# Masking attention on VectorE in five of eight slots, norms applied on ScalarE, and new ends

## The chip, the cores and the metric

The kernel runs on one core of a Trainium2 chip, as one program. TensorE is called PE in the rows (its weight loads PEld), VectorE DVE, ScalarE ACT, GpSimd POOL, and SyncE, which here only issues transfers, SP. The metric is the device time of one execution in microseconds, as the median of several runs.

## The reference, cut to what matters

Sixteen graphs of 512 nodes with 128 features go through four layers, each followed by a norm of the sum with its input. All layers use one matrix `adj` of zeros and ones.

```python
allowed = (adj > 0) | (jnp.swapaxes(adj, 1, 2) > 0) | eye          # layer 0
scores = jnp.einsum('bhqd,bhkd->bhqk', q * scale, k)               # 8 heads of 16
scores = jnp.where(allowed[:, None], scores, -jnp.inf)
attn = jax.nn.softmax(scores, axis=-1)
ctx = jnp.einsum('bhqk,bhkd->bhqd', attn, v)
...
x = _layernorm(x + attn_out, ln1_g, ln1_b)
ff = jax.nn.relu(x @ W1.T + b1) @ W2.T + b2
x = _layernorm(x + ff, ln2_g, ln2_b)
...
x = _layernorm(x + L0(x, adj))     # dense attention over allowed pairs, above
x = _layernorm(x + L1(x, adj))     # attention with one head, leaky scores, over edges
x = _layernorm(x + L2(x, adj))     # sums over neighbours for each of four relation codes
x = _layernorm(x + L3(x, adj))     # two convolutions with degree and elu
```

That makes six norms for a graph.

## The kernel before

Each graph is one slot of a pipeline. In the slot of graph g, PE works on four graphs at once: `next` projects q, k and v of graph g+1, `attn` does layer 0's attention of graph g, `mid` the rest of layer 0 and layer 1 of graph g-1, and `late` layers 2 and 3 of graph g-2. What each engine does, and in which order, is written out by hand: `PE_ORDER`, `ACT_ORDER`, `DVE_ORDER`, `POOL_ORDER` and `SP_ORDER` are lists of pieces (role.what.number) that repeat for slots 3 to 14, and `..._RAMP` and `..._DRAIN` are the lists for the slots ahead of and behind these. Each engine takes its list strictly in order, and semaphores join the lists. So a piece that waits holds up everything behind it on its engine.

Attention of one graph has these pieces. An S step is the product of queries and keys for one head and 128 queries into one of three PSUM banks (`ring`); VectorE then adds `barred` (0 for an allowed pair, -1e30 for another) and takes the row's maximum in one operation (line 1047). After 16 S steps an M step turns the maxima, ScalarE negates them into `shift`, and a transfer puts them into a row of `q_pack`, so that the second product has the maximum taken off already. A T step (lines 678 and 680) is that second product, keys by queries, followed by a product of the identity with `barred` into the same bank, which adds the mask; ScalarE takes the exponential into `probs` (line 889). Four T steps, one for each head of a group, are one of eight slots of `probs`, of which four are held at a time; a V step (line 695) then multiplies the slot by the values. T step n belongs to slot n // 4, so T.16 to T.31 are slots 4 to 7.

```python
nc.tensor.matmul(bank_of(g, "T", n)[:, :], ident16[:, :], barred[p][:, kt, :], start=False,
                 stop=True).then_inc(shifted, 1)
```

A norm is `stats` and `moments` on VectorE, `rstd` on GpSimd (lines 1255 and 1260), and `apply` on VectorE again (line 1070, four operations of 128x128 with the mean and the factor read per partition). `mid` has four norms (0 to 3), `late` two. Piece `resid.3` (line 1116) adds the sums of layer 1's attention (`gat_sum`, line 765) to its input; from it `apply.3` makes layer 2's input, `high` and `low` split that into `part_hi` and `part_lo`, and `agg` (line 783) sums them over neighbours on PE.

At the start SP loads weights, the first graph's transposed input (`x_turned<-xT`) and small columns of biases (`cols`). q and k are projected through one bank one after the other, each is split into a high and a low part, these go out to DRAM (`bounce`) and come back by heads into `q_pack` and `k_pack`. The first S step waits for that.

## Time and profile before

| what | value |
|---|---|
| median of 3 runs | 1245.96 us (1245.01 to 1255.81) |
| the profiled execution, its time | 1244.27 us |
| its span, first to last instruction | 1242.3 us |
| mean granted clock of PE | 0.967 |
| PE, DVE, ACT, POOL busy, share of the span | 94%, 74%, 56%, 24% |
| slot of graph 0, from its first S step | 47.5 us |
| twelve slots in the steady part | 847.6 us |

A row of the profile gives the line of the kernel, the engine and the operation, and then what it writes and reads by the program's names, with buffer numbers left out. A group of instructions shows its busy time, the mean duration of one in ns, and the idle time of its engine just ahead of them with what ended that. The granted clock is a share of 2.4 GHz; its two levels are 1.2 and 2.4 GHz, so that a mean of 0.66 is a mix of both. Matmuls overlap and their ends are modelled, so a PE that shows as busy throughout may still hold short waits.

### The profile page before, as it was taken

How to read it: one execution, taken by the hardware profiler on the slowest of the kernel's cores; microseconds unless marked ns; L12 is line 12 of the kernel's file. 1: busy time of each engine (PE TensorE's matmuls, PEld its weight loads, DVE VectorE, ACT ScalarE, POOL GpSimd, SP SyncE). 2: the span in 40 equal slices, each digit the busy share in tenths (PEclk: the TensorE clock that was granted, in tenths of full speed). 3: DMA queues.
4: the chain of work that ended last, by engine and by line, in shares of the span. 5: the costliest groups of instructions: out<-in, count | busy, mean ns of one | idle time of the engine just before them, and what ended most of it. 6: DMA issues, size and time to landing. Idle time of an engine off the chain costs nothing. (4 is left out here: it accounts for less than half of the span.)

```text
span 1242.3 us, 20372 instructions
## 1 busy us (share of the span) xinstructions
PE 1172.5 (94%) x6790; PEld 730.7 (59%) x6790; DVE 918.8 (74%) x3018; ACT 699.6 (56%) x1412; POOL 293.4 (24%) x346
## 2 busy tenths in 40 slices
PE   2889999999999999999999999999999999999664
PEld 1445565766666565665666576656656576655442
DVE  2767487878869697887969697896969697885533
ACT  1245557484746657474756748473755747474511
POOL 3012130304132140314123140313113131313110
PEclk8699999999999999999999999999999999999866
DMA  8551614325070613416070532507071442200000
GB/s 208 122 77 18 127 36 85 77 57 90 29 134 18 119 44 73 90 43 103 18 144 19 94 69 61 100 30 119 18 122 41 80 84 51 53 1 10 1 9 9
DMA packets 42920, 83.38 MB, mean 67 GB/s; under 512 B 7104, under 2 KB 7744, under 8 KB 42688
## 3 DMA queue, kind: packets, MB, share of 16 engines
q1 hardware_dynamic: 38208, 65.31, 25.6%
q0 software_dynamic: 4608, 16.78, 8.1%
q8 instruction: 54, 0.88, 0.3%
q14 instruction: 50, 0.41, 0.1%
HBM read 77.60 MB, written 20.97 MB: 79 GB/s over the span
## 5 line engine op out<-in xcount | busy, mean ns | idle before, releaser
L1047 DVE CUSTOM_DVE_ANT_0 ring<-ring,barred 128x512 f32<-128x512 f32 x512 | 346.2, 705 | 27.6 <-PE ring L662 27.1
L889 ACT ACTIVATE probs<-ring 128x512 f32<-128x512 f32 x512 | 278.0, 596 | 117.9 <-PE ring L680 115.3
L662 PE MATMUL ring<-k_pack,q_pack 65*128 65x512 f32 x512 | 248.7, 535 | 14.6 <-DMA k_pack<-bounce 11.6
L678 PE MATMUL ring<-q_pack,k_pack 66*128 66x512 f32 x512 | 240.0, 508 | 0.7 <-DVE maxima L1047 0.5
L680 PE MATMUL ring<-barred,ident 128*128 128x512 bf16 x512 | 200.6, 392 | 0.0
L1255 POOL TENSOR_TENSOR spread_mid<-moments_mid,eps_tile 128x4 f32<-128x4 f32 x64 | 20.4, 319 | 605.5 <-DVE moments_mid L1065 605.5
L662 PEld LDWEIGHTS ring<-k_pack,q_pack 65*128 65x128 f32 x512 | 97.8, 197 | 75.3 <-issue 34.9
L695 PE MATMUL C_bank<-probs,values 128*32 128x512 f32 x1024 | 123.1, 598 | 0.2 <-ACT probs L889 0.2
L678 PEld LDWEIGHTS ring<-q_pack,k_pack 66*128 66x128 f32 x512 | 99.4, 194 | 27.2 <-ACT probs L889 11.8
L960 ACT ACTIVATE agg_T<-B_bank 128x512 f32<-128x512 f32 x64 | 38.2, 596 | 133.1 <-PE B_bank L783 133.1
L680 PEld LDWEIGHTS ring<-barred,ident 128*128 128x128 bf16 x512 | 49.8, 97 | 105.7 <-issue 89.6
L783 PE MATMUL B_bank<-is_rel,part_hi 128*128 128x512 f16 x256 | 99.7, 390 | 8.8 <-DVE part_lo L1121 8.2
L783 PE MATMUL B_bank<-is_rel,part_lo 128*128 128x512 f16 x256 | 99.1, 387 | 0.0
L1116 DVE SCALAR_TENSOR_TENSOR resid_mid<-A_pair,gat_inv,x_bo_y 128x128 f32<-128x128 f32 x64 | 18.0, 344 | 103.2 <-PE A_pair L765 103.2
L1047 DVE DVE_READ_ACCUMULATOR2_ANT maxima<- 128x1 f32 x512 | 72.8, 142 | 0.0
L792 PEld LDWEIGHTS B_bank<-wts,agg_T 128*128 128x128 f32 x512 | 66.6, 194 | 9.9 <-issue 6.5
L765 PEld LDWEIGHTS A_pair<-h_ext,big_a 128*128 128x128 f32 x512 | 69.0, 199 | 2.6 <-ACT big_a L933 1.2
L640 PE MATMUL B_bank<-wts,late_T 128*128 128x128 f32 x512 | 67.8, 282 | 3.0 <-ACT late_T L966 3.0
L640 PEld LDWEIGHTS B_bank<-wts,late_T 128*128 128x128 f32 x512 | 64.9, 196 | 9.3 <-issue 6.1
L765 PE MATMUL A_pair<-h_ext,big_a 128*128 128x128 f32 x512 | 69.0, 282 | 0.7 <-ACT big_a L933 0.7
L792 PE MATMUL B_bank<-wts,agg_T 128*128 128x128 f32 x512 | 68.0, 277 | 0.0
L1260 POOL TENSOR_TENSOR rstd_mid<-spread_mid,half_tile 128x4 f32<-128x4 f32 x64 | 65.0, 1016 | 5.0
(140 smaller groups left out, 2054.0 us busy)
## 6 DMA issues: line engine op xcount, KB each, us to landing
q_pack<-bounce SPq DMA_DIRECT2D x128, 128.0 KB, 3.9
k_pack<-bounce SPq DMA_DIRECT2D x128, 128.0 KB, 5.6
codes<-adj POOLq DMA_DIRECT2D x16, 512.0 KB, 7.4
codesT<-adjT POOLq DMA_DIRECT2D x16, 512.0 KB, 5.3
x_turned<-xT SPq DMA_DIRECT2D x16, 256.0 KB, 3.1
bounce<-q_hi SPq DMA_DIRECT2D x16, 256.0 KB, 2.3
bounce<-q_lo SPq DMA_DIRECT2D x16, 256.0 KB, 2.4
bounce<-k_hi SPq DMA_DIRECT2D x16, 256.0 KB, 3.1
```

The source lines that it names most:

```text
L640: last = nc.tensor.matmul(nat(dst)[:, t, :], srcT[:, t * P:(t + 1) * P], wt, start=True, stop=True)
L662: nc.tensor.matmul(bank_of(g, "S", n)[:, :], q_pack[0:ONE_ROW + 1, h, t * P:(t + 1) * P], k_pack[0:ONE_ROW + 1, h, :], start=True, stop=Tr ...
L678: nc.tensor.matmul(bank_of(g, "T", n)[:, :], k_pack[:, h, kt * P:(kt + 1) * P], q_pack[:, h, :], start=True, stop=False)
L680: nc.tensor.matmul(bank_of(g, "T", n)[:, :], ident16[:, :], barred[p][:, kt, :], start=False, stop=True).then_inc(shifted, 1)
L695: last = nc.tensor.matmul(C_bank[j * SLOT:(j + 1) * SLOT, :], values[p][:, kt, grp * GROUP + j, :], probs[n % 4][:, j, :], start=(kt == 0) ...
L765: last = nc.tensor.matmul(nat(A[0])[:, n, :], big_a[:, jt, n * P:(n + 1) * P], h_ext[:, jt, 0:DIM], start=(jt == 0), stop=(jt == TILES - 1))
L783: last = nc.tensor.matmul(B[0], part[:, mt, :], is_rel[r % 2][:, mt, :], start=(mt == 0 and k == 0), stop=(mt == TILES - 1 and k == 1))
L792: last = nc.tensor.matmul(nat(B[1])[:, t, :], agg_T[n % 2][:, t * P:(t + 1) * P], w("rel", (RELATION[n] - 1) * P, RELATION[n] * P), start= ...
L889: nc.scalar.activation(probs[slot % 4][:, j, :], bank_of(g, "T", n)[:, :], ACT.Exp, scale=SCALE).then_inc(exped, 1)
L960: nc.scalar.activation(agg_T[n % 2][:, :], B[0], ACT.Copy, scale=1.0 / UP).then_inc(agg_in, 1)
L1047: nc.vector.tensor_tensor_reduce(out=bank, in0=bank, in1=barred[p][:, n % TILES, :], scale=1.0, scalar=-3e38, op0=ALU.add, op1=ALU.max, ac ...
L1260: nc.gpsimd.tensor_tensor(rstd[role][:, :], spread[role][:, :], half_tile[:, :], ALU.pow).then_inc(rstd_ready[role], 1)
```

## The change

**The mask.** In slots 1, 3, 4, 5 and 7 (`MASKED`) PE leaves the identity product out. Once the slot's four exponentials are there, VectorE sets those of pairs that are not allowed to 0 in one operation on 128x2048: `barred` holds -2^100 or 0, it adds 2^100, and takes the smaller of that and the exponential. V waits for this operation, and the next-but-one graph's `barred` too.

**The norms.** `apply` moves to ScalarE, as factor times input plus `offset`. The offset is minus the mean times the factor: VectorE makes `minus_mean` behind `moments`, and GpSimd the product behind `rstd`.

**The start.** `cols` is loaded first; identity comes with the first weights; the other weights and `rows` are loaded behind the second packing, and what is computed from them moves into graph 0's slot. q, k and v of graph 0 get a bank each. Weights are ordered so that `q_pack` and `k_pack` fill with two transfers each where it were four, and k's first ones go through ScalarE's queue. The loads of the next graphs' codes wait for score products. ScalarE does an exponential of nothing first, and PE runs 6 + 14 + 10 products on data that nobody reads (`WARM_UP`).

**The end.** In front of five pieces of the last two slots PE runs 15, 5, 30, 22 and 9 such products (`BUSY`).

All tables are written anew.

```diff
+BUSY = {('late', 'turn_h1', 0, 14): 15, ('mid', 'gat_turn', 0, 15): 5, ('late', 'agg', 0, 15): 30, ('late', 'turn_y3', 0, 15): 22, ('late', 'turn_h1', 0, 15): 9}
+WARM_UP = (6, 14, 10)
...
+MASKED = (1, 3, 4, 5, 7)
...
 DVE_ORDER = order("""
...
+    late.rel_mask.0 late.rel_mask.1 attn.no_edge.0@1 late.pre.1@3 mid.gat_inv.0@2 attn.mask.3@1 late.elu.1@3
+    late.resid.1@3 late.stats.1@3 attn.mask.4@1 attn.mask.5@1 mid.resid.3@2 mid.stats.3@2 mid.moments.3@2
...
+        def fill_pack(eng, p, group, which):
+
+            heads = slice(group * GROUP, (group + 1) * GROUP)
+            for half in range(2):
+                if which == "q":
+                    dst, src = q_pack, bounce_q[p]
+                else:
+                    dst, src = k_pack, bounce_k[p][half:half + 2]
+                eng.dma_start(dst[half * 2 * HEAD:(half + 1) * 2 * HEAD, heads, :].bitcast(F32),
+                              src.rearrange("b (d h) n -> (b d) h n", h=HEADS)[:, heads, :]).then_inc(packed[group], 16)
...
+        def proj_bank(g, n):
+
+            return (C_bank[:, :], B[0], B[1])[n] if first(g) else C_bank[:, :]
...
+                    fill_pack(sp, p, n, "q")
+                    if not first(g) or n > 0:
+                        fill_pack(sp, p, n, "k")
+                    if first(g) and n > 0:
+                        sp.dma_start(wts[:, early:], weights[:, early:]).then_inc(weights_in, 16)
+                        sp.dma_start(rows[:, :, :].rearrange("p a b -> p (a b)"),
+                                     vec_rows.partition_broadcast(P)).then_inc(rows_in, 16)
...
+            def keep_busy(src, count):
+                for _ in range(count):
+                    nc.tensor.matmul(ring[0][:, :], src[:, 0:P], src[:, 0:NODES], start=True, stop=True)
...
+                    if slot in MASKED:
+                        nc.tensor.matmul(bank_of(g, "T", n)[:, :], k_pack[:, h, kt * P:(kt + 1) * P], q_pack[:, h, :],
+                                         start=True, stop=True).then_inc(shifted, 1)
...
+                    if n in MASKED:
+                        pe.wait_ge(masked, g * len(MASKED) + (MASKED.index(n) + 1))
+                    else:
+                        pe.wait_ge(exped, g * SCORE_TILES + GROUP * (n + 1))
...
+            pe.wait_ge(warm_in, 1)
+            keep_busy(probs[3][:, 0, :].bitcast(BF16), WARM_UP[0])
+            pe.wait_ge(qkv_in, 32)
+            for n in range(3):
+                project(0, n)
+            pe.wait_ge(dve_consts, 2)
+            keep_busy(probs[3][:, 0, :].bitcast(BF16), WARM_UP[1])
+            pe.wait_ge(bounced, 64)
+            keep_busy(probs[3][:, 0, :].bitcast(BF16), WARM_UP[2])
             steps(pe, PE_PROGRAM, piece)
...
+                if what == "apply":
+                    per, src, dst = len(RESULT[role]), SOURCE[role], RESULT[role][n]
+                    act.wait_ge(offset_ready[role], g * per + (n + 1))
+                    for t in range(TILES):
+                        last = nc.scalar.activation(dst[:, t, :], src[:, t, :], ACT.Identity,
+                                                    bias=offset[role][:, t:t + 1], scale=rstd[role][:, t:t + 1])
+                    last.then_inc(normed[role], 1)
...
+                if what == "mask":
+                    kt = n % TILES
+                    dve.wait_ge(exped, g * SCORE_TILES + GROUP * (n + 1))
+                    nc.vector.scalar_tensor_tensor(
+                        probs[n % 4][:, :, :], barred[p][:, kt:kt + 1, :].broadcast_to((P, GROUP, NODES)), -NEVER,
+                        probs[n % 4][:, :, :], ALU.add, ALU.min).then_inc(masked, 1)
...
+                    alone(dve, aggregated[role], g * per + (k + 1))
+                    nc.vector.tensor_scalar(minus_mean[role][:, :].rearrange("p (t o) -> p t o", o=1),
+                                            moments[role][:, :, 0:1], -1.0, None, ALU.mult
+                                            ).then_inc(moments_ready[role], 1)
...
+                    pool.wait_ge(rstd_ready[role], g * per + (n + 1))
+                    pool.wait_ge(moments_ready[role], g * per + (n + 1))
+                    nc.gpsimd.tensor_tensor(offset[role][:, :], minus_mean[role][:, :], rstd[role][:, :],
+                                            ALU.mult).then_inc(offset_ready[role], 1)
```

PE at the end of a steady slot, before: the last two T steps (a product on `q_pack` and one on `ident` each), then four V steps (`C_bank<-probs`), and the next graph's S steps.

```order
L678 MATMUL ring<-q_pack,k_pack 128x512
L680 MATMUL ring<-barred,ident 128x512
L678 MATMUL ring<-q_pack,k_pack 128x512
L680 MATMUL ring<-barred,ident 128x512
L695 MATMUL C_bank<-probs,values 32x512 x16
L662 MATMUL ring<-k_pack,q_pack 128x512 x3
L783 MATMUL B_bank<-is_rel,part_hi 128x512
```

And after, from the last T step of slot 6, which keeps its identity product:

```order
L738 MATMUL ring<-q_pack,k_pack 128x512
L740 MATMUL ring<-barred,ident 128x512
L735 MATMUL ring<-q_pack,k_pack 128x512 x4
L758 MATMUL C_bank<-probs,values 32x512 x12
L716 MATMUL ring<-k_pack,q_pack 128x512 x2
L758 MATMUL C_bank<-probs,values 32x512 x4
L716 MATMUL ring<-k_pack,q_pack 128x512 x3
L775 MATMUL A_pair<-wts,ctx_T 128x128 x8
L849 MATMUL B_bank<-is_rel,part_hi 128x512
```

Slot 7's four products stand alone (line 735), its V step has moved behind two S steps of the next graph, and the first `agg` product behind three more and `turn_ctx`.

DVE around `resid.3` (on `gat_inv`), before:

```order
L1184 TENSOR_TENSOR resid_late<-act_out,y 128x512
L1060 BN_STATS stats_late<-resid_late 128x6 x4
L1139 TENSOR_SCALAR codes<-codes 128x2048
L1116 SCALAR_TENSOR_TENSOR resid_mid<-A_pair,gat_inv,x_bo_y 128x128 x4
L1060 BN_STATS stats_mid<-resid_mid 128x6 x4
L1065 BN_AGGR moments_mid<-stats_mid 128x2 x4
L1031 TENSOR_TENSOR barred<-barred,not_self 128x128 x4
L1014 TENSOR_SCALAR no_edge<-codes 128x2048
L1070 TENSOR_SCALAR x_y<-resid_mid,moments_mid,rstd_mid 128x128 x4
```

And after:

```order
L1138 SCALAR_TENSOR_TENSOR probs<-barred,probs 128x2048
L1260 SCALAR_TENSOR_TENSOR act_out<-act_out,pre 128x512
L1272 TENSOR_TENSOR resid_late<-act_out,y 128x512
L1148 BN_STATS stats_late<-resid_late 128x6 x4
L1138 SCALAR_TENSOR_TENSOR probs<-barred,probs 128x2048 x2
L1202 SCALAR_TENSOR_TENSOR resid_mid<-A_pair,gat_inv,x_bo_y 128x128 x4
L1148 BN_STATS stats_mid<-resid_mid 128x6 x4
L1153 BN_AGGR moments_mid<-stats_mid 128x2 x4
L1156 TENSOR_SCALAR minus_mean_mid<-moments_mid 128x4
L1138 SCALAR_TENSOR_TENSOR probs<-barred,probs 128x2048
```

Three masks (line 1138) stand ahead of `resid.3` and one behind its moments; the apply is gone from here, and the preparations of `barred` and `codes` have moved into the next slot's score steps.

SP at the start, before:

```order
L578 DMA wts<-weights 128x384
L579 DMA x_turned<-xT 128x512
L580 DMA cols<-vec_cols 128x18
L581 DMA rows<-vec_rows 128x1152
L583 DMA wts<-weights 128x2560
L601 DMA bounce<-q_hi 128x512
L601 DMA bounce<-q_lo 128x512
L601 DMA bounce<-k_hi 128x512
L601 DMA bounce<-k_lo 128x512
L609 DMA q_pack<-bounce 16x4x512 x4
L609 DMA k_pack<-bounce 16x4x512 x4
```

And after, where the first `k_pack` copies are not here but on ScalarE's queue:

```order
L609 DMA cols<-vec_cols 128x18
L610 DMA wts<-weights 128x512
L611 DMA x_turned<-xT 128x512
L629 DMA bounce_q<-q_hi 128x512
L636 DMA bounce_q<-q_lo 128x512
L631 DMA bounce_k<-k_hi 128x2x512
L638 DMA bounce_k<-k_lo 128x512
L567 DMA q_pack<-bounce_q 32x2048 x2
L621 DMA x_nat<-x 128x512
L625 DMA x_turned<-xT 128x512
```

`cols` has moved ahead, and the large loads behind the packing.

## Rows read from the trace of the kernel before

**Rows 1.** The page: busy time of an engine, and the clock in 40 slices.

```profile
PE 1172.5 (94%) x6790; PEld 730.7 (59%) x6790; DVE 918.8 (74%) x3018; ACT 699.6 (56%) x1412; POOL 293.4 (24%) x346
PEclk8699999999999999999999999999999999999866
```

**Rows 2.** Stages: length, busy PE, PEld, DVE, ACT, POOL; clock, DMA share, GB/s.

```profile
0.00:32.90 32.90, 7.33 (x19) 4.13 (x19) 7.65 (x19) 3.79 (x7) 11.95 (x16) 0.87 0.85 210
32.90:80.40 47.50, 45.91 (x174) 21.34 (x174) 30.09 (x77) 20.30 (x38) 3.01 (x2) 0.80 0.54 109
...
215.20:1062.80 847.60, 846.03 (x5091) 534.62 (x5088) 681.76 (x2258) 520.61 (x1056) 214.56 (x253) 1.00 0.37 71
...
1174.90:1210.00 35.10, 25.01 (x112) 17.57 (x112) 12.28 (x41) 7.97 (x17) 3.64 (x5) 0.66 0.02 8
1210.00:1242.30 32.30, 15.27 (x60) 9.11 (x60) 12.21 (x40) 7.10 (x14) 2.42 (x4) 0.70 0.02 9
```

**Rows 3.** The timeline of PE: start, length, instruction, in two stretches.

```profile
602.36 0.58 PE L678 MATMUL ring<-q_pack,k_pack 66*128 66x512 f32 x1
...
602.82 0.58 PE L678 MATMUL ring<-q_pack,k_pack 66*128 66x512 f32 x1
...
1131.56 0.39 PE L783 MATMUL B_bank<-is_rel,part_hi 128*128 128x512 f16 x1
1131.78 0.38 PE L783 MATMUL B_bank<-is_rel,part_lo 128*128 128x512 f16 x1
```

**Rows 4.** DVE's groups from 215.2 to 1062.8: busy, mean ns, idle before.

```profile
L1070 DVE TENSOR_SCALAR z_mid<-resid_mid,moments_mid,rstd_mid 128x128 f32<-128x128 f32 x96 | 26.7, 343 | 0.0
...
L1172 DVE SCALAR_TENSOR_TENSOR act_out<-act_out,pre 128x512 f32<-128x512 f32 x24 | 16.6, 691 | 10.7 <-ACT act_out L971 10.7
...
L1021 DVE TENSOR_TENSOR barred<-codes,codesT 128x2048 bf16<-128x2048 bf16 x12 | 14.6, 1215 | 0.0
L1116 DVE SCALAR_TENSOR_TENSOR resid_mid<-A_pair,gat_inv,x_bo_y 128x128 f32<-128x128 f32 x48 | 13.5, 344 | 74.6 <-PE A_pair L765 74.6
L1070 DVE TENSOR_SCALAR x_y<-resid_mid,moments_mid,rstd_mid 128x128 f32<-128x128 f32 x48 | 13.4, 343 | 11.7 <-POOL rstd_mid L1260 11.7
...
L1154 DVE TENSOR_SCALAR deg_inv<-degree 128x4 f32<-128x4 f32 x12 | 2.0, 163 | 0.0
```

**Rows 5.** Groups of ACT (the first: from 0 to 33 us) and of POOL.

```profile
L994 ACT ACTIVATE gat_ext<-wts 128x128 f32<-128x128 f32 x1 | 0.3, 301 | 0.0
...
L902 ACT ACTIVATE mid_T<-A_pair,cols 128x512 f32<-128x512 f32 x12 | 9.3, 777 | 15.4 <-PE A_pair L635 15.4
...
L1255 POOL TENSOR_TENSOR spread_late<-moments_late,eps_tile 128x4 f32<-128x4 f32 x24 | 4.8, 200 | 56.4 <-DVE moments_late L1065 56.4
```

**Rows 6.** The timeline of the start, and the landing of xT's transfers.

```profile
9.43 2.08 PE L648 MATMUL C_bank<-x_turned,wts 128*128 128x512 f32 x2 [9.43 <-DMA cols<-vec_cols]
...
14.52 2.08 PE L651 MATMUL C_bank<-x_turned,wts 128*128 128x512 f32 x2 [3.01 <-DVE q_lo L1037]
...
18.13 0.32 SPq L601 DMA_DIRECT2D bounce<-k_lo  x1
...
20.25 1.73 SPq L609 DMA_DIRECT2D q_pack<-bounce  x4
...
32.87 1.62 PE L662 MATMUL ring<-k_pack,q_pack 65*128 65x512 f32 x3 [11.56 <-DMA k_pack<-bounce]
...
DMA to landing us min/median/max: 2.7/7.2/11.7
```

**Rows 7.** The timeline where DVE and POOL work at once.

```profile
281.75 0.60 DVE L1031 TENSOR_TENSOR barred<-barred,not_self 128x128 bf16<-128x128 bf16 x4
281.91 1.09 POOL L1255 TENSOR_TENSOR spread_mid<-moments_mid,eps_tile 128x4 f32<-128x4 f32 x1 [27.84 <-DVE moments_mid L1065]
...
1129.61 1.28 POOL L1288 TENSOR_TENSOR y_rest<-x_y,rows 128x512 f32<-128x512 f32 x1 [1.23 <-DVE x_y L1070]
1130.23 1.21 DVE L1121 SCALAR_TENSOR_TENSOR part_lo<-x_y,part_hi 128x512 f16<-128x512 f32 x1 [0.70 <-ACT part_hi L939]
```

More of the change, by code:

```diff
@@ L235 @@
+    mid.gat_exp.1@15 mid.gat_exp.2@15 mid.gat_exp.3@15 late.elu.1@14 mid.gat_turn.0@15 mid.gat_turn.1@15
+    mid.gat_turn.2@15 mid.gat_turn.3@15 mid.apply.3@15 mid.high.0@15 late.agg.0@15 late.apply.1@14 late.agg.1@15
+    late.agg.2@15 late.agg.3@15 late.degree.0@15 late.apply.0@15 late.high.0@15 late.y3.0@15 late.near.0@15
+    late.elu.0@15 late.part.0@15 late.part.1@15 late.h1.0@15 late.near.1@15 late.elu.1@15 late.apply.1@15
 """)
@@ L263 @@
[L263 to L265 removed]
+    attn.S.23@0 attn.S.24@0 attn.S.25@0 attn.mask.1@0 attn.S.26@0 attn.S.27@0 attn.S.28@0 attn.S.29@0 attn.S.30@0
+    attn.S.31@0 attn.mask.3@0 attn.mask.4@0 next.barred.1@1 attn.no_edge.0@0 attn.mask.5@0 late.rel_mask.1@0
+    attn.mask.7@0 next.barred.2@1 attn.S.0@1 attn.S.1@1 attn.S.2@1 mid.ctx.0@0 attn.S.3@1 attn.S.4@1 attn.S.5@1
```

534 lines of the change are left out of this document (279 added, 255 removed).

## The prediction

> **What bounds the kernel now.** I read the page first, then the stages, then each engine's groups in the steady stretch, then the two ends in order of time. On the page TensorE (PE) is busy 94% of the span and VectorE (DVE) 74%, and the clock row is full except near the start and in the last slices [rows 1]. The stages say where the time is: 12 graphs take 847.6 us from one graph's first score product to the same product 12 graphs later (384 score products in the window, 32 each), so 70.6 us a graph, with PE busy 846.0, DVE 681.8 and ScalarE (ACT) 520.6 of it [rows 2]. That is PE-bound in the steady part, with DVE second at 56.8 us a graph. Busy PE is not PE at its peak, since ends of products are modelled, but with no gap in it a product taken out should shorten the period until another engine takes over. The ends are different: in the last 67 us PE works 40 us at a mean clock of 0.66 to 0.70, waiting for chains through the other engines [rows 2].
>
> **What a masked slot takes from PE.** A T step is a product for the scores and one of the identity with barred. Two T steps in a row start 0.46 us apart (602.36, 602.82); 512 columns alone take 0.22 us (1131.56, 1131.78) [rows 3]. So the identity product is worth 0.22 to 0.24 us. Twenty of 32 T steps lose it: 20 x 0.23 = 4.6 us a graph. If PE stays the bound, the period is 66.0 us.
>
> **What DVE gets.** Five masks of 128x2048 a graph. None is in the trace. The nearest rows: an f32 operation of the same form on 128x512 takes 0.691 us, and a bf16 one on 128x2048, at two elements for the time of one, 1.215 us [rows 4]. Four of the first is 2.76 us, the upper end. From the second, 2048 elements at half its pace with the same fixed part (0.691 = c + 512e, 1.215 = c + 1024e, so e = 1.02 ns and c = 0.17 us) give 0.17 + 2048 x 1.02 ns = 2.26 us, and that is what I take, since both rows lie on that line; the lower end is 2.1 us, without the fixed part. 5 x 2.26 = 11.3 us. The applies go: z_mid 26.7 us for two of the six norms, the other four groups 13.3 to 13.4 each, 80.1 us in 12 graphs, 6.7 us a graph [rows 4]. Six minus_mean operations come, at the 0.163 us of the other 128x4 ones [rows 4], and each waits for its aggregates, which I put at half as much again: 1.4 us. DVE goes from 56.8 to 56.8 - 6.7 + 1.4 + 11.3 = 62.8 us. That fits under 66.0, with 3.2 us left, where it had 13.8.
>
> So the question is which of DVE's waits remain. The longest, 74.6 us in 12 graphs (6.2 each), is in front of resid.3, for the attention sums of the middle role [rows 4]; three of the masks now stand exactly ahead of it, so it is filled. Of the 7.6 us left, 11.7 / 12 = 1.0 stands in front of an apply and goes with it; the rest is many small ones, as 10.7 / 12 = 0.9 for the elu's exponential [rows 4]. If all the remaining 6.6 stayed, DVE would need 62.8 + 6.6 = 69.4 us and the change would buy 1.2 us a graph. Most of these are waits for PE's own results, and they shrink when DVE, not PE, arrives late. I take 66.8 us, nearer to PE's end than to DVE's: **-3.8 us a graph**, bounds -4.6 and -1.2.
>
> **ACT and GpSimd (POOL).** An apply is now four ACT operations of 128x128. A copy of that size took 0.30 us, and an operation with bias and scale read per partition 0.777 on four times the columns [rows 5]: the apply lies between, nearer the first, which has its size; I take 0.43. 24 x 0.43 = 10.3 us on 520.6 / 12 = 43.4. ACT at 54 of 66.8 us is covered in total, not everywhere: exps of the last slots, turns and apply.3 stand together. POOL's extra product on 128x4 costs 0.20 us [rows 5], six a graph. The path of a norm grows by 0.27 us for that with its hand-over, and by 4 x (0.43 - 26.7 / 96) = 0.6 for the apply, together 0.9 us; in the steady part the next graph's scores hide it, in the end nothing does.
>
> **The start.** Now q's projection starts at 9.43, k's at 14.52, k_lo is sent at 18.13, packing begins at 20.25 and the first score product runs at 32.87 [rows 6]. An xT landed 2.7 us after its issue at best, 7.2 in the middle [rows 6]; cols, for which the projection waits, came third and is now first, so I put the projection at 5.0. k no longer waits for q_lo: two projections of 2.08 us, then the 1.5 us that k took from its product's end (16.60) to the sending of k_lo, is 5.7 us against 8.7. Sending and landing stay 2.1 us: 5.0 + 5.7 + 2.1 = 12.8. Packing took 12.6 us, with eight copies issued at 0.43 us each [rows 6] and the next graph's loads among them; four copies on two queues with those loads held back I put at 7.5. Bounds: 10.0 (only the 2.6 us of issuing saved) and 5.0 (1 MB at the 210 GB/s of that stretch [rows 2]). First product at 20.3: **-12.5 us**, bounds -6 and -17. Graph 0's own slot is 47.5 us at a mean clock of 0.80 [rows 2]; that is half the clock in 40% of it, 19 us. With the clock up before it DVE's maxima still pace the first scores, so I take only 2.8 of these 19 us back, and half of PE's 4.6 us, the masks taking the rest: **-5**, bounds 0 and -8.
>
> **The end.** A mean clock of 0.66 over 35.1 us and of 0.70 over 32.3 us [rows 2] means half the clock in 68% and 60% of the time. If PE's 25.0 and 15.3 busy us fall evenly, 17.0 + 9.2 = 26.2 us of products ran at half the clock and would take 13.1 us less. The dummies (15, 5, 30, 22, 9) at 0.22 to 0.43 us stand where PE waits anyway, and that gap is their cover, so they cost nothing; where it is short they delay what follows: 30 at half the clock are 12.9 us. Six norms on the path cost 6 x 0.9 = 5.4. **-7.7 us**, bounds -14 and +4.
>
> **Sum.** The profiled execution has a span of 1242.3 us and took 1244.27, 1.7 us below the median of 1245.96. Start -12.5, graph 0 -5, graph 1 -3.4, thirteen steady periods -49.4, graph 15's slot -3.6, end -7.7: -81.6. 1244.3 - 81.6 + 1.7 = **1164 us**.
>
> **Rivals.**
> First, DVE becomes the bound with its waits: the queue is in order, and each mask waits for four exps behind which the next score maxima stand, whose banks PE needs. With the 6.6 us kept, 15 slots save 1.2 us instead of 3.8: 1164 + 39 = 1203 us. For it: 62.8 us is 94% of the period, and the period has three engines above 80%. Against: the masks lie where DVE idles. Chance 0.15.
>
> Second, VectorE and POOL hold each other up. When DVE's masking of barred and its next operation run, POOL's sum of 128x4, 0.20 us long elsewhere [rows 5], takes 1.09 at 281.91; when POOL's y_rest runs, DVE's part_lo, of a form that takes 0.69 [rows 4], takes 1.21 at 1130.23 [rows 7]. A mask is 2.26 us of such work, and mask.7 starts right behind moments.3, whose rstd and offset POOL then has to compute for apply.3, high, low and the next aggregates. If each graph loses 2 us there, 15 x 2 = 30: 1194 us. Chance 0.15. The Trainium skill (SBUF — State Buffer, Who interferes with whom) says that a VectorE instruction with two SBUF inputs contends with a GpSimd instruction that reads SBUF, and that the one that issues first holds the port for the whole instruction; by that rule the two rows are one lock and this rival is the case. Against a large price: POOL is busy 214.6 of 847.6 us [rows 2].
>
> Third, the ends don't do what they should: copies take as long since the bytes are the same, and the clock still falls. Then of 12.5 + 5 + 7.7 only 2 us stay: 1187 us. Chance 0.12.
>
> Fourth, slower: the masks fill nothing. If each V waits for exps, then its mask, then frees the exps' buffers, the three run one after another, DVE's idle 13.8 us stays and its 6.0 us are added to the period: 15 x 6.0 = 90, less 25.2 at the ends: 1245.96 + 65 = 1311 us. It decides from a period of 70.6 + 25.2 / 15 = 72.3 us on, that is when more than 9.5 of the 13.8 idle us stay. The filled 6.2 us speak against it. Chance 0.04.
>
> **How the numbers follow.** My forecast has 0.54, the rivals 0.15, 0.15, 0.12 and 0.04. The first three all end faster by over 1% (below 1233.5), which is about what a measurement of this kernel can tell from no change. Faster 0.93, same 0.03, slower 0.04. The range starts where the period is 66.2 us (-9), the start -15 (-2.5) and graph 0 and the end together 12 us better: 1140. It reaches up over the second and third rival and stops short of the first at its full price: 1198.
>
> **What would show it.** In the new profile: score products of one graph 66 to 67.5 us behind those of the graph before; DVE busy near 62.8 us a graph and little idle in front of resid.3; masks at 2.2 to 2.3 us; the first score product near 20 us; a clock of 1.0 from there to nearly the end; and the end, from the sum of the last attention on, near 60 us where the last two stretches have 67.4 [rows 2]. I am wrong if a mask takes over 2.8 us, if DVE waits in front of the masks, or if PE waits for part_lo or for the masks by more than 1 us a graph.

## The result

The changed kernel takes 1259.34 us (median of 20 runs, 1251.62 to 1265.69 without one disturbed run), the kernel before 1246.24 in the same series (1238.69 to 1255.95). The ratio is 1.0096, 95% interval 1.0071 to 1.0121: **1% slower**, where 1164 us was forecast. The profiled run took 1257.14 us with a span of 1255.3.

The page of the changed kernel, busy time of two engines and the clock, answers to [rows 1]:

```profile
PE 1162.2 (93%) x6581; PEld 708.4 (56%) x6581; DVE 1019.7 (81%) x2811; ACT 842.8 (67%) x1797; POOL 326.8 (26%) x442
...
PEclk7768999999999999999999999999999999999999
```

The clock is up in the last slices, as intended, and lower than before in the first four. The stages of the changed kernel (columns as in [rows 2]; the cuts are at the first score product of graphs 0, 1, 3 and 15 and at three points of the end):

```profile
0.00:25.40 25.40, 12.86 (x42) 5.09 (x42) 7.73 (x18) 3.46 (x5) 8.66 (x11) 0.85 0.75 179
25.40:89.90 64.50, 51.65 (x152) 22.46 (x153) 39.35 (x81) 21.33 (x41) 5.08 (x7) 0.64 0.55 136
227.20:1073.40 846.20, 819.13 (x4853) 512.70 (x4849) 755.14 (x2100) 626.54 (x1344) 237.87 (x324) 1.00 0.32 76
1149.40:1187.00 37.60, 31.82 (x185) 20.21 (x182) 16.14 (x55) 19.87 (x42) 14.43 (x19) 0.98 0.02 8
1187.00:1222.70 35.70, 29.34 (x159) 17.85 (x160) 13.16 (x44) 15.91 (x35) 4.49 (x7) 0.95 0.02 8
1222.70:1255.30 32.60, 18.56 (x108) 10.96 (x106) 11.67 (x37) 12.24 (x26) 2.82 (x6) 0.92 0.02 8
```

Laid beside [rows 2], the 13.0 us of longer span fall into five pieces, cut at the same products in both traces:

| piece | before | after | difference | forecast |
|---|---|---|---|---|
| start to the first score | 32.9 | 25.4 | -7.5 | -12.5 |
| from there to the first score of graph 2 (graphs 0 and 1) | 111.6 | 129.4 | +17.8 | -8.4 |
| from there to the first score of graph 15 (13 steps) | 918.3 | 918.6 | +0.3 | -49.4 |
| from there to the first relation sum of graph 14 | 68.7 | 76.0 | +7.3 | -3.6 |
| from there to the end | 110.8 | 105.9 | -4.9 | -7.7 |

The steady step is 846.2 / 12 = 70.5 us, as before (70.6). It repeats: this trace and those of three runs below that change only the start give 70.50 to 70.53. PE is no longer busy without a gap, 819.1 of 846.2, and VectorE has 755.1 / 12 = 62.9 us, 0.1 from the forecast. Four groups of VectorE in that stretch answer to [rows 4] (busy, mean ns, idle time before them), three of ScalarE and two of GpSimd to [rows 5]:

```profile
L1138 DVE SCALAR_TENSOR_TENSOR probs<-barred,probs 128x2048 f32<-128x2048 bf16 x61 | 138.4, 2285 | 6.7 <-ACT probs L957 5.7
L1202 DVE SCALAR_TENSOR_TENSOR resid_mid<-A_pair,gat_inv,x_bo_y 128x128 f32<-128x128 f32 x48 | 13.5, 342 | 0.0
L1156 DVE TENSOR_SCALAR minus_mean_mid<-moments_mid 128x4 f32<-128x4 f32 x48 | 8.3, 173 | 7.1
L1207 DVE SCALAR_TENSOR_TENSOR part_lo<-x_y,part_hi 128x512 f16<-128x512 f32 x12 | 8.3, 692 | 13.6 <-ACT part_hi L1015 13.6
...
L969 ACT ACTIVATE z_mid<-resid_mid,offset_mid,rstd_mid 128x128 f32<-128x128 f32 x96 | 39.3, 483 | 0.2 <-POOL offset_mid L1355 0.2
L969 ACT ACTIVATE x_bo_y<-resid_mid,offset_mid,rstd_mid 128x128 f32<-128x128 f32 x48 | 19.8, 482 | 0.5 <-POOL offset_mid L1355 0.5
L969 ACT ACTIVATE x_y<-resid_mid,offset_mid,rstd_mid 128x128 f32<-128x128 f32 x48 | 19.8, 482 | 31.2 <-POOL offset_mid L1355 31.2
...
L1355 POOL TENSOR_TENSOR offset_mid<-minus_mean_mid,rstd_mid 128x4 f32<-128x4 f32 x48 | 21.7, 452 | 3.8
L1355 POOL TENSOR_TENSOR offset_late<-minus_mean_late,rstd_late 128x4 f32<-128x4 f32 x24 | 4.8, 199 | 1.9
```

A mask takes 2.285 us (forecast 2.26), the 74.6 us of idle time in front of resid.3 are gone, and the apply's operation takes 0.48 us. One norm stands out, the one behind resid.3 (x_y): ScalarE waits 31.2 us in front of it for its offset, and the mean offset of the middle role is 452 ns where that of the late role is 199. The timeline of the changed kernel around that norm of one graph shows what holds it (start, length, engine, line; it answers to [rows 7]):

```profile
364.28 0.87 DVE L1148 BATCH_NORM_STATS2 stats_mid<-resid_mid 128x6 f32<-128x128 f32 x4
365.30 0.38 DVE L1153 BATCH_NORM_AGGREGATE moments_mid<-stats_mid 128x2 f32<-128x6 f32 x4
...
366.03 1.01 POOL L1351 TENSOR_TENSOR rstd_mid<-spread_mid,half_tile 128x4 f32<-128x4 f32 x1
366.10 2.29 DVE L1138 SCALAR_TENSOR_TENSOR probs<-barred,probs 128x2048 f32<-128x2048 bf16 x1
367.12 1.33 POOL L1355 TENSOR_TENSOR offset_mid<-minus_mean_mid,rstd_mid 128x4 f32<-128x4 f32 x1
...
368.48 1.65 ACT L969 ACTIVATE x_y<-resid_mid,offset_mid,rstd_mid 128x128 f32<-128x128 f32 x4 [2.42 <-POOL offset_mid L1355]
370.16 0.63 ACT L1015 ACTIVATE part_hi<-x_y 128x512 f16<-128x512 f32 x1
370.70 0.58 ACT L963 ACTIVATE ctx_T<-C_bank 128x512 f32<-128x512 f32 x1
...
371.33 0.87 PE L775 MATMUL A_pair<-wts,ctx_T 128*128 128x128 f32 x6 [0.91 <-ACT ctx_T L963]
```

The offset starts while the mask of slot 7 runs and ends at 368.45, when the mask does (366.10 + 2.29 = 368.39): 1.33 us for an operation of 0.20. Behind it on ScalarE stand the apply, part_hi and ctx_T, and PE waits for ctx_T, in all twelve graphs (us in total, times, the longest):

```profile
PE A_pair L775 <- ACT ctx_T L963: 13.1, 12, 2.0
```

In nine of the twelve graphs the offset is held so, and ends 0.05 or 0.06 us behind the mask. In the other three the mask starts 0.03 or 0.04 us ahead of rstd, and rstd takes 3.12 us in place of 1.01:

```profile
436.41 2.29 DVE L1138 SCALAR_TENSOR_TENSOR probs<-barred,probs 128x2048 f32<-128x2048 bf16 x1
436.45 3.12 POOL L1351 TENSOR_TENSOR rstd_mid<-spread_mid,half_tile 128x4 f32<-128x4 f32 x1
```

The steps that follow two of these, from the first scores of graphs 6 and 10, take 71.2 and 72.6 us; the other ten take 70.0 to 70.5. The Trainium skill (SBUF — State Buffer, Who interferes with whom) says that a VectorE instruction with two SBUF inputs contends with a GpSimd instruction that reads SBUF, and that the order of issue decides which of the two is blocked. The trace agrees where the mask is first. Where GpSimd is first it shows no hold: rstd starts 0.07 us ahead of the mask at 366.03, and that mask takes 2.29 us like the others.

Now the start. The timeline of SyncE in graph 0, then a row of GpSimd's, then PE's timeline, then the line on landings from the view of the tile `shift`:

```profile
63.30 0.34 SPq L621 DMA_DIRECT2D x_nat<-x  x1
63.69 0.43 SPq L625 DMA_DIRECT2D x_turned<-xT  x1
64.17 0.52 SPq L652 DMA_DIRECT2D q_pack<-shift  x1
```

```profile
60.18 0.45 POOL L1361 TENSOR_TENSOR ff_bias<-rows 128x128 f32<-128x128 f32 x1 [32.35 <-DVE rows L1281]
```

```profile
61.27 1.92 PE L758 MATMUL C_bank<-probs,values 128*32 128x512 f32 x16
73.14 1.22 PE L735 MATMUL ring<-q_pack,k_pack 66*128 66x512 f32 x2 [9.95 <-DMA q_pack<-shift]
```

```profile
DMA to landing us min/median/max: 1.9/5.4/8.9
```

The second shift goes out behind graph 1's x, which waits until GpSimd has read graph 0's, up to 63.2 us. GpSimd had waited 32.35 us for VectorE's operation on `rows`, which stands among graph 0's score maxima in VectorE's order and runs at 59.75. The shift lands 8.9 us after its issue; PE waits 9.95 us for it, and the clock of the stretch is 0.64.

### The profile page after: what moved, and what is told of

The parts are those of the page before. It is cut to its first block, busy times and chain, and to the rows that moved or that the text cites. A ratio compares the mean times of both kernels' runs of the same rounds, so it can differ in the third digit from the quotient of the medians.

```text
span 1255.3 us, 20308 instructions
## 1 busy us (share of the span) xinstructions
PE 1162.2 (93%) x6581; PEld 708.4 (56%) x6581; DVE 1019.7 (81%) x2811; ACT 842.8 (67%) x1797; POOL 326.8 (26%) x442
## 4 chain that ended last, share of the span: by engine, by line
PE 47%; DVE 24%; ACT 14%; issue 7%; POOL 4%; DMA 2%; SPq 0%; DVEq 0%; ACTq 0%; POOLq 0%
PE B_bank L849 9%; DVE probs L1138 6%; PE ring L716 6%; PE A_pair L797 5%; PE A_pair L791 4%; PE B_bank L858 4%; DVE ring L1131 4%; ACT big_b L1005 3%; ACT probs L957 2%; DVE stats_mid L1148 2%; DVE big_b L1187 2%; POOL rstd_mid L1351 2%; PE B_bank L871 2%; ACT x_y L969 2%; ACT big_b L999 2%
## 5 line engine op out<-in xcount | busy, mean ns | idle before, releaser
L1138 DVE SCALAR_TENSOR_TENSOR probs<-barred,probs 128x2048 f32<-128x2048 bf16 x80 | 182.4, 2295 | 26.8 <-ACT probs L957 25.6
L1346 POOL TENSOR_TENSOR spread_mid<-moments_mid,eps_tile 128x4 f32<-128x4 f32 x64 | 13.0, 202 | 630.7 <-DVE moments_mid L1153 630.5
L735 PE MATMUL ring<-q_pack,k_pack 66*128 66x512 f32 x320 | 136.6, 478 | 17.8 <-DMA q_pack<-shift 10.4
L758 PE MATMUL C_bank<-probs,values 128*32 128x512 f32 x1024 | 130.7, 618 | 3.3 <-DVE probs L1138 2.8
L738 PE MATMUL ring<-q_pack,k_pack 66*128 66x512 f32 x192 | 91.9, 499 | 1.0 <-DVE maxima L1131 0.5
L735 PEld LDWEIGHTS ring<-q_pack,k_pack 66*128 66x128 f32 x320 | 58.4, 197 | 60.3 <-ACT probs L957 28.1
L740 PE MATMUL ring<-barred,ident 128*128 128x512 bf16 x192 | 77.4, 403 | 0.0
L831 PEld LDWEIGHTS A_pair<-h_ext,big_a 128*128 128x128 f32 x512 | 65.4, 192 | 14.8 <-issue 8.4
L1351 POOL TENSOR_TENSOR rstd_mid<-spread_mid,half_tile 128x4 f32<-128x4 f32 x64 | 72.2, 1129 | 5.0
L858 PEld LDWEIGHTS B_bank<-wts,agg_T 128*128 128x128 f32 x512 | 63.7, 192 | 5.6 <-ACT agg_T L1036 2.9
L858 PE MATMUL B_bank<-wts,agg_T 128*128 128x128 f32 x512 | 65.0, 275 | 0.0
```

Of the source, the lines that this page charges most:

```text
L735: nc.tensor.matmul(bank_of(g, "T", n)[:, :], k_pack[:, h, kt * P:(kt + 1) * P], q_pack[:, h, :], start=True, stop=True).then_inc(shifted, 1)
L738: nc.tensor.matmul(bank_of(g, "T", n)[:, :], k_pack[:, h, kt * P:(kt + 1) * P], q_pack[:, h, :], start=True, stop=False)
L758: last = nc.tensor.matmul(C_bank[j * SLOT:(j + 1) * SLOT, :], values[p][:, kt, grp * GROUP + j, :], probs[n % 4][:, j, :], start=(kt == 0) ...
L831: last = nc.tensor.matmul(nat(A[0])[:, n, :], big_a[:, jt, n * P:(n + 1) * P], h_ext[:, jt, 0:DIM], start=(jt == 0), stop=(jt == TILES - 1))
L858: last = nc.tensor.matmul(nat(B[1])[:, t, :], agg_T[n % 2][:, t * P:(t + 1) * P], w("rel", (RELATION[n] - 1) * P, RELATION[n] * P), start= ...
L1138: nc.vector.scalar_tensor_tensor(probs[n % 4][:, :, :], barred[p][:, kt:kt + 1, :].broadcast_to((P, GROUP, NODES)), -NEVER, probs[n % 4][: ...
```

## The experiments

Theories: **A**, VectorE's queue of 62.9 us and its waits is the new bound; **B**, the mask of slot 7 holds up GpSimd's offset and through it PE; **C**, the applies on ScalarE make the loop longer; **P**, PE's work is the bound and an identity product costs its full price; **O**, PE's pieces in the new order take longer; **D**, the start loses to shared transfers and SyncE's order, or to the half clock. "Step" is the mean of 12 graphs from graph 3 to graph 15. All runs change the kernel after; ratios are to the kernel before, measured beside each.

**Masks cut short, no masks, three masks.**

```
- probs[n % 4][:, :, :], barred[...].broadcast_to((P, GROUP, NODES))      # thin: 0:32 of each head's columns, most of the mask left out
- MASKED = (1, 3, 4, 5, 7)
+ MASKED = ()          # the second run; (1, 3, 7) in the third
```

> The changed kernel with each of the five mask instructions cut from 512 to 32 columns per head, at the same place in VectorE's order; most of the masking is left out, so the output is not the reference's. Theory A (VectorE's queue is the new bound: 63.0 us of work and 7.4 us of waits that it cannot fill make the 70.4 us step): work falls by about 5 x 2.0 = 10 us, the step falls to what PE's 68.1 us of work allows, 67 to 68.5 us, and the time to 1215 to 1235 us. Rival C (the norms' applies on ScalarE with their offset on GpSimd make the loop long, the masks do not): the step stays at 70 us or above and the time within 1 percent of the changed kernel's.

> The changed kernel with no slot masked by VectorE: the identity product is back in all eight slots, everything else as in the change. VectorE has 51.5 us of work, PE 20 x 0.23 us more, about 72 us with the gaps that it has now. Theory A: PE bounds again, the step is that of the kernel before, 70.0 to 70.9 us, so the time moves by under 5 us. Rival C: the step is 71.5 us or more, because the longer norms lie in the loop whoever masks, and the time is 15 us or more above the changed kernel's.

> The changed kernel with three masked slots (1, 3, 7) instead of five; the two masks that stand straight ahead of the third attention residual are gone and their slots have PE's product again. VectorE 63.0 - 2 x 2.29 = 58.4 us of work, PE 68.1 + 8 x 0.23 = 69.9 us with its gaps, less what of the 2.3 us of gaps VectorE made. Theory A: the step falls to 67.5 to 69.0 us, 1222 to 1242 us in all. Theory P (PE bounds the changed kernel, as predicted): the step grows to 71 us or more. Rival C: no change beyond 0.5 us a step.

The steady stretch, from graph 3 to graph 15, with thin masks, with none and with three (columns as in [rows 2]):

```profile
231.40:1058.80 827.40, 813.29 (x4816) 511.45 (x4848) 641.90 (x2099) 625.16 (x1346) 223.20 (x324) 1.00 0.32 77
```

```profile
231.40:1092.70 861.30, 859.74 (x5032) 529.87 (x5088) 628.73 (x2039) 631.97 (x1345) 224.35 (x324) 1.00 0.31 74
```

```profile
234.00:1094.30 860.30, 834.76 (x4901) 518.14 (x4945) 703.03 (x2076) 629.35 (x1344) 237.48 (x325) 1.00 0.31 75
```

Steps of 68.95, 71.78 and 71.69 us; 1238.3 us (ratio 0.9916, 0.9886 to 0.9946), 1278.2 (1.0221, 1.0167 to 1.0275) and 1276.1 (1.0217, 1.0156 to 1.0278). The first step lies just above the 67 to 68.5 us that A expected and well below C's 70. Three things follow. Twenty identity products are worth 71.78 - 68.95 = 2.8 us, 0.14 each on average, not 0.23. Without masks PE is busy throughout, at a step 1.15 us above that of [rows 2]; C had named so long a step and put it down to the applies, which the cut applies below decide. And A falls: with VectorE at 703.0 / 12 = 58.6 us the step is longer than with 62.9. P named a step above 71 us for three masks, and it came; but 12 x 0.14 = 1.7 us should have come off 71.78, and 0.1 did. The mean offset of the middle role is 493 ns there, against 218 with thin masks and 247 with none. B fits: with five masks it costs 70.52 - 68.95 = 1.57 us a step, with three 1.6 at the mean price of an identity product, or 1.1 at the prices of slots 1, 3 and 7 themselves, which are given further down.

**Slot 7.** First its mask moved behind the next graph's first two maxima, then its slot unmasked.

```
- mid.moments.3@2 attn.mask.7@1 attn.S.0 attn.S.1 mid.low.0@2
+ mid.moments.3@2 attn.S.0 attn.S.1 attn.mask.7@1 mid.low.0@2

- MASKED = (1, 3, 4, 5, 7)
+ MASKED = (1, 3, 4, 5)
```

> The changed kernel with the mask of slot 7 moved behind the first two maxima of the next graph, out of the place behind the third norm's moments. Theory B (GpSimd's offset of that norm is held up by the mask: 0.41 us on average, 1.3 us for this one, against 0.21): the mean offset falls to 0.20 to 0.25 us, and the step by 1.0 to 1.5 us to 69.0 to 69.4, 1238 to 1247 us in all. Rival A (VectorE's 63 us of work are the bound, wherever they stand): the step stays at 70.2 us or more. A second way to no gain: the product of slot 7 with the values then waits for the mask on PE, and a gap before it takes the place of the one before the turn of the contexts.

> The changed kernel with slot 7 unmasked: four masks (1, 3, 4, 5), none behind the third norm's moments; PE has four identity products more, 0.145 us each by the runs with thin and with no masks (71.8 - 68.9 over 20), 0.6 us. Theory B: the offset falls to 0.21 us, the step is that of thin masks plus 0.6 us, 69.3 to 69.8 us, 1243 to 1252 us in all. Rival A: VectorE's work falls by 2.3 us, and the step with it, to 68.1 us, 1230 us in all. Rival P: the step grows to 71 us.

Moved: the offset is back at 217 ns, but the step is 75.9 us and the time 1324.4 (1.0613, 1.0539 to 1.0688). PE now waits 45.2 us in 12 graphs, 3.8 each, 3.6 of it for the mask in front of slot 7's product with the values, and its clock in that stretch is 0.95: the second way to no gain, and worse than none. Unmasked: step 69.36, 1243.0 us (0.9958, 0.9928 to 0.9987), inside B's expectation and outside A's 68.1 and P's 71. Four later traces with the same four masks and steady order give 69.35 to 69.43. Its mean offset is 209 ns. Its steady stretch, and the timeline of the place shown above:

```profile
234.30:1066.60 832.30, 819.60 (x4865) 515.36 (x4897) 727.32 (x2087) 628.00 (x1345) 222.58 (x324) 1.00 0.32 77
```

```profile
370.95 1.01 POOL L1351 TENSOR_TENSOR rstd_mid<-spread_mid,half_tile 128x4 f32<-128x4 f32 x1
372.03 0.20 POOL L1355 TENSOR_TENSOR offset_mid<-minus_mean_mid,rstd_mid 128x4 f32<-128x4 f32 x1
372.27 1.65 ACT L969 ACTIVATE x_y<-resid_mid,offset_mid,rstd_mid 128x128 f32<-128x128 f32 x4 [1.36 <-POOL offset_mid L1355]
...
375.33 1.07 PE L775 MATMUL A_pair<-wts,ctx_T 128*128 128x128 f32 x8
```

PE no longer waits for ctx_T. The piece from graph 15's first score to graph 14's first relation sum goes from 76.0 to 70.4 us as well, so 5.6 of the 7.3 us that graph 15 lost had the same cause.

**Where the unmasked step's 1.15 us come from.** Applies back on VectorE, each one or two pieces behind its moments; PE's steady table of the kernel before, but for slot 7's product with the values, one score and one relation mask; applies cut to 16 columns of one tile, all but the first late one; slot 7's product back at the table's end.

```
+ nc.vector.tensor_scalar(dst[:, t, :], src[:, t, :], moments[..], rstd[..], ALU.subtract, ALU.mult)   # no masks
+ PE_ORDER = <the table before>                          # no masks; then MASKED = (1, 3, 4, 5)
+ for t in range(1): nc.scalar.activation(dst[:, t, 0:16], ...)       # no masks; then (1, 3, 4, 5)
- attn.S.0 attn.S.1 mid.V.7 attn.S.2                     # (1, 3, 4, 5)
+ attn.S.0 attn.S.1 attn.S.2  ...  attn.V.6 mid.V.7@0
```

> No slot masked, as in the run without masks, and the norms' applies back on VectorE (offset and negated mean dropped, each apply one or two pieces behind its moments). PE's table is unchanged. Without masks the step was 71.8 us with PE busy throughout, 1.4 us above the kernel before, which does the same products in another order. Theory O (the new order on PE costs the 1.4 us): the step stays at 71.5 to 72.0 us, the time within 6 us of the run without masks. Rival C (applies and offset on ScalarE and GpSimd cost them, by waits too short to be seen): the step falls to 70.2 to 70.8 us and the time to 1255 to 1265 us.

> No slot masked, norms on ScalarE, but PE's steady table that of the kernel before (the product of slot 7 with the values left behind the next graph's second score, one score tile and one relation mask moved so that the tables fit). Theory O (the 1.4 us that the unmasked step stood above the kernel before, 71.8 against 70.4, come from the order of PE's pieces): the step falls to 70.2 to 70.8 us, the time to 1255 to 1263 us. Rival C (they come from the applies on ScalarE or another engine's order): it stays at 71.5 us or more, about 1278 us.

> Slots 1, 3, 4 and 5 masked and PE's steady table that of the kernel before, with the same adjustments. Theory O: the step of the four masked slots, 69.3 us, falls by 1.4 us to 67.6 to 68.3 us, 1220 to 1230 us in all. Rival (VectorE's masks are placed for the new table: PE waits for maxima or masks elsewhere): 69.3 us or more, no gain over 1243 us.

> No slot masked, and each norm's apply on ScalarE but the first late one cut to 16 columns of one tile: about 1.6 us less of ScalarE in five norms, most of the normalising left out. Rival C (ScalarE's applies make the 71.8 us step, through short waits of PE): the step falls to 70.0 to 70.8 us, 1250 to 1262 us in all. Theory O (the order of PE's pieces): it stays at 71.4 to 71.9 us.

> Slot 7 unmasked and the applies cut as in the run without masks, most of the normalising left out. If the longer norms on ScalarE still hold the loop of the 69.3 us step, it falls by 0.5 us or more, to 68.7 us or less; if PE's own work is the whole step, it stays at 69.0 to 69.4 us.

> Slot 7 unmasked, and its product with the values back behind that of slot 6, where the kernel before has it, instead of behind the next graph's second score. Theory O in this one place: the step falls by 0.3 to 1.0 us from 69.3. Rival: the scores that stood ahead of it covered the wait for its exponentials, and the step rises by up to 1 us.

The first three decide nothing: steps of 78.8, 80.5 and 82.0 us (1382.9, 1376.3 and 1394.4 us; ratios 1.108, 1.105, 1.119), since a table of one engine does not fit the others' and new waits came; in the first, from 300 to 720 us, VectorE waits 11.9 us for rstd and PE 18.3 us for maxima. The cut applies are clean: 71.56 us without masks (1265.3 us, 1.0127, 1.0058 to 1.0196) and 69.23 with four (1233.4, 0.9871, 0.9808 to 0.9933), so ScalarE's time for them is worth 0.1 to 0.2 us a step, and C falls (most of what these two runs gain besides, 7.3 and 5.2 us, lies in the end). Slot 7's product at the end gives 70.21 us (1253.9, 1.0033, 0.9996 to 1.0069), 0.85 more than where the change has it: one piece of PE's order can move the step by that much, but this piece the other way. O is left as the likely cause of the 1.15 us. The traces speak for it: in the run without masks PE idles 861.30 - 859.74 = 1.6 us in 12 graphs, so the 1.15 us a graph lie between the starts of its own products. By these distances the products of `codes` and `is_rel` take 2.74 us a graph where the kernel before has 2.05, and those of `mid_T` and `wts` 3.03 where it has 2.63. In the kernel before, a quarter of these products stand 0.03 us ahead of an S or T step, the others 0.22 and 0.43 us ahead of a product of another kind or their own; in the new order at most an eighth stand ahead of an S or T step. But other products fall, short waits can hide in a PE that shows as busy, and no run changes these neighbours alone, so O is not shown.

**The start.** The shift ahead of graph 1's x; then codes and packs reordered; again, with the bounce ahead of the shift and GpSimd's memsets ahead of graph 0's codes; the latter with slot 7 unmasked; a third order, also with slot 7 unmasked, with loads held until the packs have landed.

```
- attn.x.0@0 next.xT.0@1 attn.pack.1@0 attn.M.0@0 attn.x.0@1 next.xT.0@2 attn.M.1@0 next.bounce.0@1 ...
+ attn.x.0@0 next.xT.0@1 attn.pack.1@0 attn.M.0@0 next.xT.0@2 attn.M.1@0 attn.x.0@1 ...              # shift first
+ attn.pack.1@0 next.xT.0@1 attn.x.0@0 rest attn.M.0@0 next.xT.0@2 attn.M.1@0 attn.x.0@1 ...         # start
+ attn.pack.1@0 next.xT.0@1 attn.x.0@0 rest attn.M.0@0 next.bounce.0@1 next.bounce.1@1 next.xT.0@2 attn.M.1@0 ...  # start 2
- pool.wait_ge(xT_loaded, 16)          # graph 0's codes
+ pool.wait_ge(qk_lo, 2)               # start, start 2, start 3; codes of graphs 1 and 2 later too
```

> The changed kernel with graph 0's second shift transfer ahead of graph 1's x load in SyncE's first table. Theory D (the 9.95 us wait of PE in graph 0 is SyncE's order: the x load waits for GpSimd, which waits for the late rows): the shift is issued about 62 us instead of 64.2 and lands in 2 to 4 us instead of 8.9, the wait falls under 3 us, and with it part of the half-clock stretch behind it: 8 to 14 us less. Rival (the transfer is late because the weights and rows fill the DMA engines then): it still lands 7 us or more after its issue and at most 3 us are won.

> The changed kernel with the transfers of the start in another order: graph 0's codes only after its projection's second k copy, graph 1's and 2's codes later (after S.8 of graph 0 and S.4 of graph 1), the second pack of heads ahead of x and xT, weights and rows behind those, the second shift ahead of graph 1's x. Theory D (the start lost what it won to transfers that share the 16 DMA engines and to SyncE's order): the bounce lands in 3 to 5 us, the first scores come at 19 to 23 us, graph 0's step falls from 64.5 to under 55 us, and the time by 10 to 20 us. Rival (graph 0's step is long because PE is at half clock from the small share of work in it): the step stays over 60 us and the win under 7 us.

> The changed kernel with the start's transfers reordered once more: as in the start run, but the memsets of the pack rows ahead of graph 0's codes, and graph 1's bounce ahead of graph 0's second shift, so that its pack does not wait behind it. Theory D: pack issued at about 13 us instead of 17.3, first scores at 20 to 23 us, graph 0's step 50 to 55 us instead of 64.5 as PE's 10 us wait for the pack of graph 1 goes too: 13 to 20 us less than the changed kernel, 1240 to 1247 us. Rival (half clock): the step stays over 59 us and the win under 8 us.

> Slot 7 unmasked and the start's transfers as in the second start run. If the two gains are independent, the time is that of the run without slot 7's mask (1243 us) less what the second start run wins over the changed kernel: 1223 to 1231 us by theory D, 1236 to 1243 us by its rival.

> Slot 7 unmasked, start with the second pack of heads only after the first has landed, weights, rows and x after the second, graph 1's codes after S.16. Theory D (the DMA engines are shared, about 250 GB/s for all): first scores at 20 to 23 us, no wait of S.16 for k_pack (9.8 us in the second start run), S.0 of graph 2 at 140 to 148 us instead of 158.6, 1215 to 1228 us in all. Rival (the half clock, which comes from PE waiting for the maxima): S.0 of graph 2 at 152 us or later.

With five masks: 1254.4 us (1.0064, 1.0034 to 1.0093), 1252.4 (1.0039, 1.0002 to 1.0076), 1249.6 (1.0005, 0.9963 to 1.0047). The shift lands in 1.8 us in the first, and PE's wait for it is gone, but 7.1 us before graph 1's first score take its place: the bounce of graph 1 stands behind the shift. In the other two the bounce of graph 0 lands in 2.0 to 3.8 us, where it took 7.8 to 8.9 beside the codes; yet the packs go out no earlier in the one (17.6 us, behind GpSimd's memsets) and take 12.3 us instead of 8.1 in the other, so the first score stays at 25 to 26 us. (The waits of 10 us for packs, of which the later expectations speak, stand in front of that first score, not inside graph 0; I had misread them.) Graph 0's step is 61.1, 60.1 and 52.2 us, where the changed kernel has 64.5; in the eleven other runs that leave the start as it is, it lies between 61.7 and 67.6, so that only the last stands clear of the spread. With slot 7 unmasked the second start gives 1226.4 us (0.9861, 0.9790 to 0.9932), the third 1236.3 (0.9895, 0.9858 to 0.9933), and graph 0's step is 61.8 us in the second start's kernel, which sends the same transfers as the one with 52.2, and 62.8 in the third's: the clock from 45 to 65 us is 0.59 and 0.50 in these two, against 0.83. So the last pair fills PE's waits for the maxima of graph 0, beside the same kernel without the fill:

```
+ if role == "attn" and what == "S" and g == 0 and 3 <= n < 24:
+     for _ in range(2): nc.tensor.matmul(A[0], warm[:, 0:P], warm[:, 0:NODES], start=True, stop=True)
```

> Slot 7 unmasked, the second start, and before each of scores 3 to 23 of graph 0 two 128x512 bf16 products into a bank that nothing uses then. If graph 0's step is long because of the half clock, and the clock falls because PE waits there for the maxima, the granted clock in 25 to 85 us is 0.8 or more (0.50 to 0.59 in the run without them), S.0 of graph 2 comes at 140 to 148 us instead of 158.6, and the time is 8 to 15 us below the run beside it. Rival (the waits for transfers set it): the added products change nothing or cost up to 42 x 0.2 = 9 us.

> The same kernel as the run with slot 7 unmasked and the second start, 1226 us from four runs; here beside the one with added products, on one chip: 1222 to 1242 us, below both the kernel before and the changed one.

Start and graph 0 of the filled kernel, then of the one without (columns as in [rows 2]):

```profile
0.00:24.10 24.10, 11.86 (x42) 4.80 (x42) 8.46 (x12) 3.46 (x5) 8.70 (x11) 0.81 0.74 182
24.10:76.30 52.20, 48.94 (x194) 21.34 (x198) 39.81 (x87) 20.68 (x41) 4.00 (x5) 0.86 0.52 140
```

```profile
0.00:25.40 25.40, 13.67 (x42) 6.24 (x42) 8.09 (x11) 3.46 (x5) 8.70 (x11) 0.91 0.73 178
25.40:83.90 58.50, 52.77 (x154) 22.62 (x156) 40.00 (x87) 21.64 (x41) 4.00 (x5) 0.63 0.49 127
```

1227.6 us (0.9853, 0.9805 to 0.9901) against 1233.8 (0.9889, 0.9855 to 0.9923). With forty-two products that nothing reads, graph 0's step is 52.2 us at a clock of 0.86; the kernel without them has 58.5 at 0.63 here and 61.8 at 0.54 in its first trace, of the slowest of four runs. The clock and graph 2's first score, at 144.7 us, came as expected; the 8 to 15 us of gain did not: it is 6.2 us between the medians, the runs of the two overlap (1223.2 to 1232.6, 1225.9 to 1241.1), and the ratio of the unfilled kernel's first series, 0.9861, is that of the filled one. So the half clock is part of graph 0's loss, by one trace with the fill and two without; how much of the time it takes, and how the 17 us that graph 0 lost part between the clock and the transfers, stays open. Both versions beat the kernel before and the changed one; the filled one is 1.5% below the kernel before.

## Why the prediction was wrong

Of the 95 us between the forecast and the result, 50 lie in the thirteen steady steps, 26 in graphs 0 and 1, 11 in graph 15's slot, 5 ahead of the first score and 3 in the end.

**"Twenty of 32 T steps lose it: 20 x 0.23 = 4.6 us a graph. If PE stays the bound, the period is 66.0 us": the failed step.** It lets the full price of each identity product come off the period, and takes for granted that the rest of PE's work costs what it cost. By the runs the twenty give 2.83 us, and the rest costs 1.15 us more in the new order. The steady sum as measured is 70.63 + 1.15 - 2.83 + 1.57 = 70.52; the forecast had -4.6 and +0.8. Of the 3.7 us that it missed by, 1.8 are the identity products, 1.15 the order, whose cause was not shown, and 0.8 the hold-up behind slot 7's mask, beyond the 0.8 that the forecast left for waits.

The price itself, "0.22 to 0.24 us", was right where T steps have room. Three T steps of slot 5 up to the next product, with identity products in the run without masks and without them in the changed kernel, take 365.11 - 363.62 = 1.49 and 358.53 - 357.75 = 0.78 us, 0.24 apiece:

```profile
363.62 0.48 PE L738 MATMUL ring<-q_pack,k_pack 66*128 66x512 f32 x1
...
365.11 1.05 PE L831 MATMUL A_pair<-h_ext,big_a 128*128 128x128 f32 x8
```

```profile
357.75 0.94 PE L735 MATMUL ring<-q_pack,k_pack 66*128 66x512 f32 x3
...
358.53 1.05 PE L831 MATMUL A_pair<-h_ext,big_a 128*128 128x128 f32 x8
```

In slot 7 the four steps without identity products take 365.08 - 363.12 = 1.96 us, because PE waits there for the exponentials that free the banks:

```profile
363.12 0.82 PE L735 MATMUL ring<-q_pack,k_pack 66*128 66x512 f32 x2
...
364.16 0.99 PE L735 MATMUL ring<-q_pack,k_pack 66*128 66x512 f32 x2 [0.22 <-ACT probs L957]
...
365.08 2.78 PE L758 MATMUL C_bank<-probs,values 128*32 128x512 f32 x24
```

From the starts in the traces without masks and with thin ones, four T steps get shorter by 0.71, 0.91 and 0.67 us in slots 3, 4 and 5, and by 0.20 and 0.27 in slots 1 and 7: 2.76 of the 2.83. The forecast looked for waits on VectorE, not for those that PE would meet itself.

**Rivals.** The +1.57 is the second rival, given 0.15, at 2 us a graph: place, mechanism and size were right, and the run without slot 7's mask shows it. The forecast named that mask as its place and still left it out of the sum, because of GpSimd's small busy time; it is the length of VectorE's operation, not GpSimd's share, that sets the price. The first rival (VectorE is the bound) gave the period nearest to the measured one, 69.4 us, by luck: VectorE's 62.9 us still left room, as three masks with less work were slower. The fourth, slower by masks that fill nothing, did not happen: VectorE's idle time fell from 13.8 to 7.6 us a graph, and the kernel is slower for other reasons.

**VectorE and ScalarE: right.** 62.9 us against 62.8, masks 2.285 against 2.26. The apply's operation is 0.48 against 0.43, and by the cut applies it does not matter in the steady part.

**The start: half right, then wrong.** The first score came at 25.4, not 20.3: packing took 8.1 us (7.5 forecast), but the bounce landed in 7.8 to 8.9 us instead of 2.1: it now goes out from 6.64 us on, beside graph 0's codes of 4.89 and 5.65, and where these wait, it lands in 2.0 to 3.8. Graph 0's "-5" became +17.0. The loads held back brought VectorE's operation on `rows` into graph 0's slot, where GpSimd, graph 1's x and the second shift came to wait for it one behind the other, and the clock of the slot fell from 0.80 to 0.64. That is the third rival in kind, but it had no price above zero; nothing in the forecast followed the queues past the first score. With every change tried the first score of graph 2 came no earlier than 144.7 us, against 144.5 before.

**The end: right in mechanism.** -4.9 us against -7.7, with the clock of the last two stretches at 0.95 and 0.92 where it was 0.66 and 0.70 [rows 2]; without slot 7's mask it is 104.0 us long, -6.8. Graph 15's slot, -3.6 in the forecast, lost 7.3 to the same hold-up: 5.6 of them come back without that mask.

## What to carry to other kernels

Before moving a long two-input operation to VectorE, look at what GpSimd has to do while it runs: here a GpSimd operation of 0.2 us on a chain lasted as long as the rest of the mask, so such work belongs where GpSimd has nothing urgent. Price a product that is taken out place by place, by its neighbours with and without it and by what they would then wait for: here it was worth 0.24 us in one slot and 0.07 in another. Where loads are held back, follow what is computed from them through every queue that takes its pieces in order.
